# A graph kernel's attention stage: another order of additions, one-hots and weighings in VectorE's slot

### What does this kernel compute?

```python
h = jnp.maximum(_layernorm(x, axis=-1), 0.0)
x_ = h @ W                                   # 3125 x 64
el, er = x_ @ Wl.T, x_ @ Wr.T                # 3125 x 4 heads
e = el[src] + er[dst]
e = jnp.exp(jax.nn.leaky_relu(e, negative_slope=0.2))
rowsum = jax.ops.segment_sum(e, src, num_segments=N)
w = e / jnp.maximum(rowsum, EPS)[src]
heads = [jax.ops.segment_sum(w[:, hd:hd + 1] * x_[dst], src, num_segments=N) for hd in range(H)]
out = jax.nn.elu(jnp.stack(heads, axis=1) + b)
return x + out.reshape(N, H * 64)
```

### What does the change do?

VectorE's slot of the last stage is put into another order. Before it was: one-hots, tile numbers into registers, then weighing and addition by turns, and the fourth addition right behind the third. Now the tile numbers come first, then the first addition, the one-hots, the second addition, and from there weighing and addition by turns, with the third weighing last. What is computed is the same, and no other engine's program changes.

```diff
             for s in range(T3[LAST] + 2):
-                if s < GROUPS:
-                    at_least(dve, hot3_w, s - 3)
-                    hot_group(s).then_inc(hot3, 1)
+
                 g = s - 5
                 if 0 <= g < GROUPS:
                     ids = tile_ids(DVE, by_src, g)
-                for u in range(4):
-                    if u < 3 and 0 <= s - 3 < GROUPS:
-                        weigh(s - 3, u, places)
-                    if 0 <= g < GROUPS:
+                for u in range(5):
+                    if u < 4 and 0 <= g < GROUPS:
                         dve.wait_ge(summed3, 4 * g + u + 1)
                         add_sum(4 * g + u, ids[u], bank[u][:, 0:AW], added3, acc, AW)
+                    if u == 0 and s < GROUPS:
+                        at_least(dve, hot3_w, s - 3)
+                        hot_group(s).then_inc(hot3, 1)
+                    if 1 <= u <= 3 and 0 <= s - 3 < GROUPS:
+                        weigh(s - 3, u - 1, places)
                 for k in [k for k in range(TILES) if T3[k] == s - 1]:
                     finish(k)
```

### What does the profiler show before the change?

The page is one execution under the profiler, slowest core; times in us unless marked ns, Lnnn a source line. Parts: engine busy times, 40 slices in busy tenths (PEclk is TensorE's granted clock), DMA queues, the critical chain, the costliest instruction groups (busy, mean ns, idle before and its releaser), DMA issues.

```text
span 1916.8 us, 33663 instructions
## 1 busy us (share of the span) xinstructions
PE 1643.7 (86%) x7493; PEld 1054.4 (55%) x7493; DVE 1519.2 (79%) x5076; ACT 947.1 (49%) x2711; POOL 1324.6 (69%) x1356
## 2 busy tenths in 40 slices
PE   6999999689899999897787777787788888888886
PEld 3456555456566655554444454454466656556664
DVE  8999978577677877649888888888488888888887
ACT  2422577255455555445565565654154445444543
POOL 0077777677777777747777777777577777777770
PEclk9999999699999999998999999999687888897777
DMA  6322211456556655543333333333211111111110
GB/s 201 134 92 89 84 51 45 140 148 166 155 153 162 159 154 157 155 134 104 106 106 105 105 107 104 105 106 106 54 32 34 37 34 35 34 37 34 34 34 12
DMA packets 101881, 184.23 MB, mean 96 GB/s; under 512 B 33058, under 2 KB 44812, under 8 KB 101692
## 3 DMA queue, kind: packets, MB, share of 16 engines
q0 software_dynamic: 55680, 116.29, 23.9%
q1 hardware_dynamic: 46012, 65.80, 9.7%
HBM read 125.19 MB, written 56.79 MB: 95 GB/s over the span
## 4 chain that ended last, share of the span: by engine, by line
PE 19%; POOL 13%; DVE 11%; issue 9%; DMA 5%; DVEq 3%; ACT 0%; ACTq 0%
POOL arena L468 13%; PE bank L723 8%; DMA arena<-y_rows,dst_idx 5%; PE bank L616 4%; DVE acc L1219 4%; DVE zbuf L1361 2%; PE bank L731 2%; PE bank L501 2%; DVEq L332 1%; DVE zbuf L1367 1%; PE turn L604 1%; DVE hots L1232 1%; PE turn L518 1%; PE turn L520 1%; DVEq L1219 0%
## 5 line engine op out<-in xcount | busy, mean ns | idle before, releaser
L468 POOL DMA_INDIRECT arena<-y_rows,dst_idx x782 | 757.8, 969 | 267.3 <-issue 211.4
L616 PE MATMUL bank<-arena,hot 128*128 x1664 | 478.5, 409 | 139.5 <-DMA arena<-y_rows,dst_idx 92.4
L468 POOL DMA_INDIRECT arena<-attention_rows,src_idx x391 | 379.4, 970 | 131.4 <-issue 108.2
L616 PEld LDWEIGHTS bank<-arena,hot 128*128 128x128 f32 x1664 | 290.8, 194 | 323.4 <-issue 296.7
L1219 DVE TENSOR_TENSOR acc<-bank,acc 128x256 f32 (+1 forms) x832 | 352.3, 423 | 122.8 <-PE bank L616 68.9
L723 PE MATMUL bank<-arena,hot 128*128 128x260 f32 x832 | 311.8, 501 | 73.5 <-DVE acc L1219 72.5
L501 PE MATMUL bank<-arena,hT 128*128 128x512 f32 x700 | 334.0, 608 | 0.1
L446 POOL DMA_INDIRECT slots<-arena x176 | 185.5, 1054 | 146.4 <-DVE arena L1077 90.4
L723 PEld LDWEIGHTS bank<-arena,hot 128*128 128x128 f32 x832 | 173.0, 237 | 175.9 <-ACT hot L861 79.5
L1219 DVE TENSOR_TENSOR xb<-bank,xb 128x256 f32 x416 | 173.7, 418 | 60.2 <-PE bank L616 55.1
L748 ACT ACTIVATE arena<-arena,src_hi 128x128 f16<-128x128 f16 x392 | 145.3, 562 | 131.9 <-DVE arena L1087 131.9
(11 more groups left out here) (237 smaller groups left out, 2224.0 us busy)
## 6 DMA issues: line engine op xcount, KB each, us to landing
y_rows<-arena SPq DMA_DIRECT2D x200, 256.0 KB
arena<-y_rows,dst_idx POOLq DMA_INDIRECT x782, 2.8
arena<-attention_rows,src_idx POOLq DMA_INDIRECT x391, 2.4
arena<-in_L_gnn_W SPq DMA_DIRECT2D x16, 256.0 KB, 4.9
out<-arena SPq DMA_DIRECT2D x24, 128.0 KB
slots<-arena POOLq DMA_INDIRECT x176
xb<-in_x SPq DMA_DIRECT2D x1, 1280.0 KB, 6.5
xb<-in_x SPq DMA_DIRECT2D x1, 1152.0 KB
```

The lines of the kernel that those rows point to most:

```text
L468: pool.indirect_dma_start(out=ring[:, c % RING, :], out_offset=None, in_=table, in_offset=bass.IndirectOffsetOnAxis(ap=o.idx[:, c:c + 1], ...
L616: last = pe.matmul(sum_ps[p % 3][:, v * D:(v + 1) * D], hot[:, ring_slot(g, 2 * h + v), :], ring_rows[layer][:, bass.ds(places[2 * h + v], ...
```

### How long did it take before?

| | |
|---|---|
| time, median of 3 (lowest to highest) | 1920.57 us (1919.77 to 1922.24) |
| the profiled execution: its time, its span | 1918.7 us, 1916.8 us |
| mean granted TensorE clock | 0.922 |
| busy TensorE, VectorE, ScalarE, GpSimd | 86%, 79%, 49%, 69% |
| gathers of the last stage (L468, attention_rows) | 391, busy 379.4 us |
| additions `acc<-bank,acc` (L1219) | 832, busy 352.3 us, mean 423 ns |
| products of the last stage (L723) | 832, busy 311.8 us |

### What happened to the run time?

Change in run time: -0.96%.

The kernel after takes 1902.28 us (median of 4, 1900.95 to 1907.14) against 1920.17 us before on the same chip: a ratio of 0.9904, 95% interval 0.9885 to 0.9923. It is faster by 17.9 us; the profiled spans differ by the same amount, 1916.8 to 1898.9 us.

A forecast was written before the change was run, and what follows sets the result against it. VectorE's order was taken to bound the last stage, TensorE just behind. About 0.16 us a slot over 104 slots gave 17 us, cut by a third to 11 us: 1909 us predicted, range 1893 to 1923.

The forecast's parts named there:

- The sum per slot: VectorE's slot in the last stage: two gains less one exposed read, about 0.16 us a slot, 17 us over 104 slots.
- The weighing that now stands ahead of the fourth addition: End of VectorE's slot: it fills the 0.21 us gap between the third addition's end and the fourth's start.
- The weighing that covers the read ahead of the scores: End of VectorE's slot: the last weighing covers part of the 0.38 us gap before the scores, counted at 0.15 us.
- moving the one-hots away from the read of the tile numbers: Head of VectorE's slot: the read loses the one-hots' cover, exposing an estimated 0.2 us of 0.48 us.
- the third taken off for TensorE: Last stage: TensorE, slow after idling behind long slots, sets the pace in such stretches, cutting the gain to 11 us.
- the next bound: GpSimd's gathers, one per 1.25 us, end at 1870.4 us; with three to four slots after, nothing below about 1892 us.
- The way to the other side: Tile numbers take the whole 0.48 us, scores' read stays uncovered: 0.1 us lost per full-clock slot, 1929 us; slower 0.17.

### Why was the prediction right, and the step of it that was wrong?

The time predicted was 1909 us in a range of 1893 to 1923, faster; measured were 1902.28 us, 17.9 us less than before.

**The main cause.** In the last stage VectorE works through its program in order, and the sum of its own operations and gaps sets the length of a slot, the work on one group of four chunks. The new order makes a plain slot 0.18 us shorter (4.33 to 4.15 us from one score operation to the next), and a slot with a `normalise`, which divides a complete tile's sums, 0.27 us; over 104 groups the stage shrinks from 514.9 to 496.4 us, which is all of the gain. The rival was that the earlier additions help by freeing TensorE's PSUM banks earlier. When three of TensorE's four products were each held back by one more addition, which more than undoes that, the stage grew by 3.8 us only and the additions waited no longer (45.2 against 45.4 us). So the gain didn't come through TensorE.

**The sum per slot was right in total, 0.16 us, and each of its three terms was too small.** Three terms were added up. The weighing that now stands ahead of the fourth addition was counted at 0.21 us, the idle time shown; it is worth 0.30 us, since an operation without a wait also overlaps the one in front (start to start 0.33 instead of 0.63 us). The weighing that covers the read ahead of the scores was counted at 0.15 us and gave 0.23 (0.81 to 0.58). Against them, moving the one-hots away from the read of the tile numbers was counted at 0.2 us and costs about 0.35: the read of the tile numbers and ScalarE's exponentials kept the next operation off until 0.57 us behind the short score operation whatever VectorE did, so that the one-hots had been free there. With the one-hots moved alone the kernel took 1953.82 us, 31.5 us more than before. The errors cancel, 0.30 + 0.23 - 0.35 = 0.18, and that they do is luck.

**The step that failed is the third taken off for TensorE.** The forecast went from 17 to 11 us because TensorE, at a clock of 0.50 behind each `normalise`, was to set the pace in such stretches. It doesn't, as the slots show when they are sorted by clock. `finish` writes out the tile one slot after its `normalise`, and in the kernel before TensorE's clock is below full mostly in that slot and the one behind it. In the kernel before, the plain slots behind a `finish` last 4.43 us in the median whether the granted clock in them is below 0.65 (15 slots) or above 0.95 (5 slots); in the kernel after, the other plain slots last 4.15 us at the low clock (8) and 4.16 us at the high one (11), and those behind a `finish` 4.30 us at the low clock (13) and 4.65 us at the high one (3). In the kernel before, the slots with a `finish` last 5.35 us in the median at the low clock (7) and 5.36 us over all 23. The slow group of products behind a `normalise` falls into this long slot, and VectorE adds what TensorE made a slot ago. The whole 17 us arrived.

**The gathers were rightly seen as the next bound, though its place was put too low.** The forecast had nothing to gain below about 1892 us, from gathers that run at one per 1.25 us whatever VectorE does and end at 1870.4 us. In the kernel after they end at 1875.1 us. With the tile numbers read a slot earlier, the gap of 0.40 us ahead of the first addition went, but the kernel took 1900.09 us: VectorE waited 28.5 us for gathered rows instead, and the last gather ended at 1878.0 us. With the one-hots left in place and only weighing and addition swapped in each pair, the kernel took 1909.27 us, with 24.2 us of such waits; I had expected 1893 to 1900. The gathers started later and took 507.0 us from first to last, 9.9 more than in the kernel before. So "whatever VectorE does" was wrong: in six traces all 404 gathers that started 0.05 to 0.25 us behind the start of a weighing or the one-hots took over 0.97 us instead of 0.94, and none of the 423 that started so behind an addition. Why, the runs don't show; how far it accounts for the 9.9 us wasn't measured.

**The way to the other side** was that the read of the tile numbers costs 0.48 us and nothing covers the read ahead of the scores, for a loss of 0.1 us a slot and 1929 us. Its own terms give more, 0.48 - 0.21 = 0.27 us a slot, or 28 us over 104 slots. Moving the one-hots cost 0.35 us, between the 0.2 of the forecast and this 0.48, but the last weighing did cover part of the other read, and the long slots gained as well.

### What carries over to other kernels?

On an engine that works in order and sets the pace, write down the start-to-start distances of one slot: wherever an operation waits for the one in front, or for a register read, put an independent one between. Count such a fill as the gap plus the overlap, and ask of each operation that is moved whether it had been running in a shadow where it was free. Before a share is taken off for another engine's slow stretches, compare the pacing engine's slots inside and outside of them. And measure how far the last work stands behind the last transfer: here one reordering used up most of that distance, 29.8 to 7.3 us.

### What did the runs show of the hardware?

- Waiting for the operation right in front costs: two additions of 0.42 us, the second waiting on the semaphore of the first, start 0.63 us apart; operations that don't wait for the one in front start 0.33 to 0.34 us apart in the same stage. The Trainium skill, "VectorE: DVE Perf Modes", section "The DRAIN you can't avoid", says of eight copies with a semaphore after each, against one after the last alone, that "the semaphore costs nothing extra here". Every addition here signals a semaphore too; what costs 0.30 us in this trace is a wait on it with nothing else in between, and for that the measurement decides.
- A read of four tile numbers that the next operation uses keeps that operation off until 0.59 us behind the start of the short one ahead of the read. The same read costs nothing where its registers are used a slot later (0.33 us from one-hots to next addition, read in between). The Trainium skill, "DMA: Bandwidth & Descriptors", section "Latency and other measured facts", gives a floor of about 600 ns for a `tensor_load`. If this read is such a load, the 0.59 us from start to start come near it, for a value that is wanted at once.
- TensorE at a granted clock below 0.65, where 0.50 is 1.2 GHz, left VectorE's slot time as it was, 4.15 against 4.16 us in the kernel after.
- A gather that GpSimd starts 0.05 to 0.25 us behind the start of a VectorE operation with all operands in SBUF (weighing, one-hots) took over 0.97 us in 404 of 404 cases, and in 0 of 423 behind an addition that reads PSUM; 0.94 us is usual.
